# Every 125-row transfer on the SyncE queue issued as 120 rows and 5 rows

### Which function is being tuned?

```python
x = x + gcn(layernorm(x), edges)                # relu(A_norm @ (x @ W) + b)
x = x + lstm_step(layernorm(x))                 # 3 gates of 1024 x 1024, state zero
x = x + sage2(layernorm(x), edges)              # twice: h @ W_self + mean_A(h) @ W_neigh + b
x = x + moe(layernorm(x))                       # 8 experts, each x @ W_e + b_e, weighted by a softmax gate
```

### What does the change do?

`move` issues one transfer as two, rows 0 to 119 and rows 120 to 124, each adding 16 to the semaphore; all waits on these semaphores count 32 for one tile. All transfers of 125 rows on SyncE's queue go through it: edges, rows, residuals, biases, counts, stores, output. Some of the changed lines:

```diff
+WIDE = 120
+LANDED = 32
...
+            def move(to, source, landed):
+
+                sp.dma_start(to[0:WIDE], source[0:WIDE]).then_inc(landed, 16)
+                sp.dma_start(to[WIDE:P], source[WIDE:P]).then_inc(landed, 16)
...
-                sp.dma_start(xin[0][:], x_t[t]).then_inc(x_landed, 16)
+                move(xin[0][:], x_t[t], x_landed)
...
             def load_res(u, source, t, h):
 
                 if u >= 2:
-                    sp.wait_ge(stored[t % 2], 16 * (u // 2))
-                sp.dma_start(xo[t % 2][:], source[t][:, h * HALF:(h + 1) * HALF]).then_inc(res_landed[t % 2], 16)
+                    sp.wait_ge(stored[t % 2], LANDED * (u // 2))
+                move(xo[t % 2][:], source[t][:, h * HALF:(h + 1) * HALF], res_landed[t % 2])
 
             def store(u, target, t, h):
                 sp.wait_ge(out_ready, u + 1)
-                sp.dma_start(target[t][:, h * HALF:(h + 1) * HALF], xo[t % 2][:]).then_inc(stored[t % 2], 16)
+                move(target[t][:, h * HALF:(h + 1) * HALF], xo[t % 2][:], stored[t % 2])
...
-                sp.dma_start(a_16[:], counts_d[:, t * P * TILES:(t + 1) * P * TILES]).then_inc(a16_landed, 16)
+                move(a_16[:], counts_d[:, t * P * TILES:(t + 1) * P * TILES], a16_landed)
```

More of the change, by code:

```diff
@@ L303, in _ @@
         def _(sp):
+            def move(to, source, landed):
+                sp.dma_start(to[0:WIDE], source[0:WIDE]).then_inc(landed, 16)
+                sp.dma_start(to[WIDE:P], source[WIDE:P]).then_inc(landed, 16)
             sp.dma_start(gdst[:], dst_g).then_inc(edges_in, 16)
-            sp.dma_start(src_i[:], src_c).then_inc(edges_in, 16)
-            sp.dma_start(dst_i[:], dst_c).then_inc(edges_in, 16)
+            move(src_i[:], src_c, edges_in)
+            move(dst_i[:], dst_c, edges_in)
             sp.wait_ge(stat_ready, 1)
@@ L329, in load_bias @@
                     sp.wait_ge(bias_used, m)
-                sp.dma_start(bias[:], b[h * HALF:(h + 1) * HALF].partition_broadcast(P)).then_inc(bias_landed, 16)
+                move(bias[:], b[h * HALF:(h + 1) * HALF].partition_broadcast(P), bias_landed)
             def load_res(u, source, t, h):
                 if u >= 2:
-                    sp.wait_ge(stored[t % 2], 16 * (u // 2))
-                sp.dma_start(xo[t % 2][:], source[t][:, h * HALF:(h + 1) * HALF]).then_inc(res_landed[t % 2], 16)
+                    sp.wait_ge(stored[t % 2], LANDED * (u // 2))
+                move(xo[t % 2][:], source[t][:, h * HALF:(h + 1) * HALF], res_landed[t % 2])
             def store(u, target, t, h):
                 sp.wait_ge(out_ready, u + 1)
-                sp.dma_start(target[t][:, h * HALF:(h + 1) * HALF], xo[t % 2][:]).then_inc(stored[t % 2], 16)
+                move(target[t][:, h * HALF:(h + 1) * HALF], xo[t % 2][:], stored[t % 2])
             def load_a_lo(a, t):
@@ L361, in prep_loads @@
                         sp.wait_ge(ps_full, job_t(s, t - 2, 1) + 1)
-                    sp.wait_ge(stored[t % 2], 16 * ((U0[s - 1] + TILES + t) // 2 + 1))
-                    sp.dma_start(x_buf(s, t)[:], source[t]).then_inc(xin_landed[t % 2], 16)
+                    sp.wait_ge(stored[t % 2], LANDED * ((U0[s - 1] + TILES + t) // 2 + 1))
+                    move(x_buf(s, t)[:], source[t], xin_landed[t % 2])
             def acc_load(t):
-                sp.wait_ge(stored[t % 2], 16 * ((U0[3] + TILES + t) // 2 + 1))
-                sp.dma_start(acc[:, t, :], x3_t[t]).then_inc(acc_landed[t], 16)
+                sp.wait_ge(stored[t % 2], LANDED * ((U0[3] + TILES + t) // 2 + 1))
+                move(acc[:, t, :], x3_t[t], acc_landed[t])
             sp.wait_ge(counts_ready, 1)
-            sp.dma_start(counts_d, counts[:, 0:NODES * TILES]).then_inc(counts_out, 16)
+            move(counts_d, counts[:, 0:NODES * TILES], counts_out)
             sp.wait_ge(big_ready, 1)
@@ L412, in _ @@
                 if layer == 0:
-                    sp.wait_ge(counts_out, 16)
+                    sp.wait_ge(counts_out, LANDED)
                 for h in range(HALVES):
@@ L444, in _ @@
                 sp.wait_ge(ps_free, J_END - TILES + t + 1)
-                sp.dma_start(out_t[t], acc[:, t, :]).then_inc(final, 16)
-            sp.wait_ge(final, 16 * TILES)
+                move(out_t[t], acc[:, t, :], final)
+            sp.wait_ge(final, LANDED * TILES)
         @block.gpsimd
@@ L641, in adjacency @@
                     a = A0[s] + h * TILES + t
-                    expand(a, t, a_16[:], 16 * (a - A0[2] + 1),
+                    expand(a, t, a_16[:], LANDED * (a - A0[2] + 1),
                            J_STAGE[s] + FUSED + h * 3 * TILES + 2 * t - 3 if t >= 2 else None)
@@ L677, in _ @@
             V = nc.vector
-            dve.wait_ge(edges_in, 48)
+            dve.wait_ge(edges_in, 16 + 2 * LANDED)
             V.tensor_reduce(gmin[:], gdst[:], AX.X, ALU.min)
@@ L736, in beside @@
                 if q == 1:
-                    dve.wait_ge(x_landed, 16 * t + 16)
+                    dve.wait_ge(x_landed, LANDED * (t + 1))
                     V.bn_stats(bn[0][:, 0, :], xin[0][:, 0:HALF])
@@ L812, in stats @@
                 if s == 4:
-                    dve.wait_ge(acc_landed[t], 16)
+                    dve.wait_ge(acc_landed[t], LANDED)
                 else:
-                    dve.wait_ge(xin_landed[i], 16 * ((s - 1) * TILES // 2 + t // 2 + 1))
+                    dve.wait_ge(xin_landed[i], LANDED * ((s - 1) * TILES // 2 + t // 2 + 1))
                 V.bn_stats(bn[i][:, 0, :], tile[:, 0:HALF])
@@ L849, in _ @@
             for h in range(HALVES):
-                dve.wait_ge(bias_landed, 16 * (h + 1))
+                dve.wait_ge(bias_landed, LANDED * (h + 1))
                 for t in range(TILES):
@@ L862, in _ @@
                                                 tmp[t % 2][:], ALU.mult, ALU.add))
-                    dve.wait_ge(res_landed[t % 2], 16 * (u // 2 + 1))
+                    dve.wait_ge(res_landed[t % 2], LANDED * (u // 2 + 1))
                     V.scalar_tensor_tensor(xo[t % 2][:], tmp[t % 2][:], 0.0, xo[t % 2][:], ALU.max, ALU.add).then_inc(out_ready, 1)
@@ L906, in first_gate @@
                 if t == 0:
-                    dve.wait_ge(bias_landed, 16 * 3)
-                    dve.wait_ge(counts_out, 16)
+                    dve.wait_ge(bias_landed, LANDED * 3)
+                    dve.wait_ge(counts_out, LANDED)
                 pre_gate(J_LSTM + first_pass(t), t, t)
@@ L918, in _ @@
                     m = 2 + 3 * h + g
-                    dve.wait_ge(bias_landed, 16 * (m + 1))
+                    dve.wait_ge(bias_landed, LANDED * (m + 1))
                     for t in range(TILES):
@@ L947, in _ @@
                             z_low(j0 + FUSED + 2 * TILES + t, HI0[s] + FUSED + t, t)
-                    dve.wait_ge(bias_landed, 16 * (8 + 2 * layer + h + 1))
+                    dve.wait_ge(bias_landed, LANDED * (8 + 2 * layer + h + 1))
                     for t in range(TILES):
@@ L962, in _ @@
                         if layer == 0:
-                            dve.wait_ge(stored[t % 2], 16 * (u // 2))
+                            dve.wait_ge(stored[t % 2], LANDED * (u // 2))
                             V.tensor_scalar(xo[t % 2][:], tmp[t % 2][:], 0.0, None, ALU.max).then_inc(out_ready, 1)
                         else:
-                            dve.wait_ge(res_landed[t % 2], 16 * ((u - TILES * 2) // 2 + 1))
+                            dve.wait_ge(res_landed[t % 2], LANDED * ((u - TILES * 2) // 2 + 1))
                             V.tensor_tensor(out=xo[t % 2][:], in0=tmp[t % 2][:], in1=xo[t % 2][:], op=ALU.add).then_inc(out_ready, 1)
@@ L1176, in fused @@
                         else:
-                            pe.wait_ge(xin_landed[t % 2], 16 * ((s - 1) * TILES // 2 + t // 2 + 1))
+                            pe.wait_ge(xin_landed[t % 2], LANDED * ((s - 1) * TILES // 2 + t // 2 + 1))
                         for g in range(2):
```

### What did one profiled run look like?

The page is one execution under the profiler, slowest core; times in us unless marked ns, Lnnn a source line. Parts: engine busy times, 40 slices in busy tenths (PEclk is TensorE's granted clock), DMA queues, the critical chain, the costliest instruction groups (busy, mean ns, idle before and its releaser), DMA issues.

```text
span 2525.3 us, 24642 instructions
## 1 busy us (share of the span) xinstructions
PE 2274.4 (90%) x9830; PEld 1779.0 (70%) x9830; DVE 824.6 (33%) x1575; ACT 492.2 (19%) x829; POOL 439.2 (17%) x105
## 2 busy tenths in 40 slices
PE   1899775998994899989999998999999999999998
PEld 0577564776773777767877776866777777777777
DVE  6998535443343611122221215712111111111111
ACT  2896442310111221122221222200000000000000
POOL 4000102222220220210212200231222232222220
PEclk9999897999997899999999998998999999999999
DMA  3001322113112221212322223100001100000002
GB/s 92 27 33 69 97 91 102 61 53 99 42 58 92 87 80 50 76 48 96 112 74 82 69 67 127 43 34 0 34 33 45 55 33 33 33 33 33 33 33 81
DMA packets 52931, 154.27 MB, mean 61 GB/s; under 512 B 3340, under 2 KB 3797, under 8 KB 52713
## 3 DMA queue, kind: packets, MB, share of 16 engines
q1 hardware_dynamic: 36998, 90.09, 10.9%
q0 software_dynamic: 15840, 62.92, 7.2%
HBM read 124.27 MB, written 28.73 MB: 61 GB/s over the span
## 4 chain that ended last, share of the span: by engine, by line
PE 68%; DMA 18%; DVE 8%; ACT 2%; issue 2%; SPq 1%; DVEq 0%; ACTq 0%
PE ps L1053 58%; DMA x_d<-xo 7%; DMA a<-counts_d 5%; PE ps L1134 3%; PE ps L1136 2%; ACT a_hi L570 2%; PE ps L1064 2%; DMA xin<-x_d 2%; DVE hot_k L723 1%; PE ps L1249 1%; DVE counts L732 1%; DVE xo L934 1%; DMA bias<-lstm_b 1%; DVE xin L830 1%; PE ps L1166 1%
## 5 line engine op out<-in xcount | busy, mean ns | idle before, releaser
L1053 PE MATMUL ps<-w_hi,xt_hi 128*125 128x512 f32 x2560 | 1033.6, 404 | 49.5 <-DVE xt_lo L876 26.8
L1053 PE MATMUL ps<-w_lo,xt_hi 128*125 128x512 f32 x2560 | 1017.4, 397 | 0.0
L1053 PE MATMUL ps<-w_hi,xt_lo 128*125 128x512 f32 x2560 | 1015.7, 397 | 0.0
L1053 PEld LDWEIGHTS ps<-w_hi,xt_hi 128*125 128x125 f32 x2560 | 480.3, 188 | 174.5 <-issue 46.1
L1053 PEld LDWEIGHTS ps<-w_hi,xt_lo 128*125 128x125 f32 x2560 | 479.2, 187 | 121.7
L1053 PEld LDWEIGHTS ps<-w_lo,xt_hi 128*125 128x125 f32 x2560 | 479.8, 187 | 112.3
L996 DVE SCALAR_TENSOR_TENSOR acc<-ps,lg,acc 125x512 f32<-125x512 f32 x160 | 120.1, 751 | 743.4 <-PE ps L1053 742.8
L461 POOL TENSOR_TENSOR w_lo<-w_raw,w_hi 128x4096 fp32r<-128x4096 f32 x31 | 280.5, 9049 | 11.1 <-issue 8.5
L1134 PE MATMUL ps<-z_hi,a_hi 125*125 125x512 f32 x400 | 166.2, 415 | 37.1 <-ACT a_hi L570 35.4
L459 POOL CAST w_hi<-w_raw 128x4096 fp32r<-128x4096 f32 x31 | 111.9, 3609 | 313.7 <-DMA w_raw<-expert_w 137.5
L570 ACT ACTIVATE a_hi<-a 125x1250 fp32r<-125x1250 uint16 x40 | 102.6, 2565 | 326.7 <-DMA a<-counts_d 326.7
(11 more groups left out here) (138 smaller groups left out, 1425.8 us busy)
## 6 DMA issues: line engine op xcount, KB each, us to landing
w_raw<-expert_w POOLq DMA_DIRECT2D x16, 2048.0 KB, 8.6
x_d<-xo SPq DMA_DIRECT2D x60, 250.0 KB
w_raw<-lstm_w POOLq DMA_DIRECT2D x6, 2048.0 KB, 11.2
a<-counts_d SPq DMA_DIRECT2D x40, 305.2 KB
xo<-x_d SPq DMA_DIRECT2D x40, 250.0 KB
xin<-x_d SPq DMA_DIRECT2D x18, 500.0 KB
w_raw<-sage_wn POOLq DMA_DIRECT2D x4, 2048.0 KB, 10.6
w_raw<-sage_ws POOLq DMA_DIRECT2D x4, 2048.0 KB, 11.6
```

Source lines behind the costliest of these rows:

```text
L1053: last = mm(dst[0:P, :], xt[:, t, k, :], w[i][:, k, :], start=k == 0 and n == 0, stop=k == KC - 1 and n == 2)
```

### What were the times without the change?

| what | before |
|---|---|
| time, 3 runs | 2540.44 us (2537.97 to 2547.55) |
| span of the profiled execution | 2525.3 us |
| TensorE matmuls (PE) busy | 2274.4 us, 90% |
| VectorE / ScalarE / GpSimd busy | 824.6 / 492.2 / 439.2 us |
| chain that ended last | PE 68%, DMA 18%, DVE 8% |
| DMA, mean | 61 GB/s, 154.27 MB |
| SyncE's queue (q1) | 90.09 MB, 36998 packets |
| weight half `w_raw<-expert_w`, 2048 KB | lands in 8.6 us (median) |
| SyncE's wait for the last `out_rows` store | 5.8 us |

### What happened to the run time?

Run time went down by 6.7%.

With the transfers issued as 120 and 5 rows the kernel takes 2374.44 us (4 runs, 2371.57 to 2378.33), against 2543.99 us for the kernel before (4 runs, 2537.97 to 2548.66). The ratio is 0.9333, with a 95% interval of 0.9312 to 0.9354: 169.6 us less. The forecast was 2428 us, in a range whose lower end was 2385 us. The direction was right; the measured gain is half again as large as the 112 us forecast.

A forecast was written before the change was run, and what follows sets the result against it. The prediction took TensorE as the bound where it runs, its 251 us of idle time lying mostly in tile trips to HBM and back. Savings of 42, 40, 12, 10 and 8 us made 112: 2540 to 2428 us, between 2385 and 2490.

The forecast's parts named there:

- That transfers sat on about five engines, and that this set the pace: Tile trips to HBM and back: 125-row transfers set the pace, on about five of sixteen DMA engines, share 0.28 to 0.29.
- That a store or a counts load would take 3 to 4 us instead of 6.31 and 7.36: Stores and counts loads: 3 to 4 us each if 120 rows spread over fifteen engines, five-row piece and extra issue included.
- That the second issue costs some 0.3 us, and at worst makes the kernel slower: SyncE: about 0.3 us more per issue; if 120 rows don't spread wider, about 2590 us; chance of slower 0.04.
- That in GCN the handoff from a store to the next residual load would fall below TensorE's time for a tile: GCN aggregation: store-to-load handoff falls below TensorE's tile of 20 matmuls, under 5 us, and counts arrive ahead of TensorE.
- The sum: Whole kernel: the forecast savings come to 112 us, so 2540 becomes about 2428 us; the experts gain nothing.
- PE's wait for the converted counts: TensorE's waits for a_hi, the converted counts tile: of 52.0 us, about 42 go.
- PE's waits for rows, `xt_lo` and `tmp`: TensorE's waits of 36.1, 26.8 and 9.8 us behind row loads and stores: about 40 go; normalisation and conversion remain.
- other idle time of PE, both ends included: TensorE: about 12 us from smaller waits of that kind, and 8 from the first load and last store.
- busy time of PE, by the clock: GCN aggregation: about 10 us saved because the granted clock of 0.86 rises once the engine idles less.
- profiled executions against the medians, before and after: Whole kernel: the prediction's sum has no term for the profiled execution's place among the runs, counted as 0 us.

### Why the prediction had the direction right and the size wrong

The main cause is the number of DMA engines that a transfer runs on. The kernel before kept its 125-row transfers on five of sixteen engines: in its GCN aggregation no slice got past 0.3 DMA share and 134 GB/s. With 120 rows on fifteen engines slices reach 0.9 and 310 GB/s. The cause is shown by changing the row counts alone: 115 and 10 rows, with as many issues and the same waits, took 2501.75 us against 2533.49 us for the kernel before in the same set of runs, while 112 and 13 rows took 2372.79 us, as fast as 120 and 5 (2374.44 us). The small packets count the engines: 15 more per transfer for 120 and 5 rows, 10 more for 115 and 10, 24 more for 112 and 13.

**That transfers sat on about five engines, and that this set the pace.** Right. It was read from a mean DMA share of 0.28 to 0.29 with transfers in flight most of the time; the slices of the DMA view, with their flat top at 3 tenths, would have said it more firmly.

**That a store or a counts load would take 3 to 4 us instead of 6.31 and 7.36.** Right, and a little cautious for the stores: on the chain after they take 2.1 to 2.9 us, and the two counts loads left on it 2.9 and 4.3 us. The loads of whole rows, twice as large, shrank less: from 9.1 to 10.9 us down to 6.0 to 8.6 us.

**That the second issue costs some 0.3 us, and at worst makes the kernel slower.** The cost is real, and a little over the forecast: the counts load held SyncE's queue 250 ns at the median before, and 317 + 326 ns after. It doesn't show in the time, since a transfer that carries it lands 3 to 4 us sooner.

**That in GCN the handoff from a store to the next residual load would fall below TensorE's time for a tile.** It did, but its price was not paid tile by tile. The aggregation's matmuls, 20 for each tile, took 116.1 us from first to last before and 110.8 after. It was VectorE that fell behind: its last residual add started 27.4 us behind TensorE's last tile before, and 3.7 us after. TensorE paid for that at the end of the stage, when the next stage's rows had to wait for the last stores: its waits for these rows and for `xt_lo` came to 38.8 us in that stage before, and to 7.6 after.

**The sum.** Here the prediction failed: 112 us were forecast, and 169.6 measured. Three terms were too small: the waits for rows, the busy time by the clock, and the place of the profiled execution among the runs, which was put at nothing though the span of 2525.3 us and the median were known to differ by 15 us. Term by term, from the two traces:

| term | forecast | measured |
|---|---|---|
| PE's wait for the converted counts | 42 | 37.2 (52.0 to 14.8) |
| PE's waits for rows, `xt_lo` and `tmp` | 40 | 58.2 (72.7 to 14.5) |
| other idle time of PE, both ends included | 20 | 26.8 |
| busy time of PE, by the clock | 10 | 26.5 (2274.4 to 2247.9) |
| profiled executions against the medians, before and after | 0 | 20.9 |

The first four make 148.7 us, the difference of the two spans. In the first, the counts loads kept what was promised: behind them PE's wait fell from 35.4 to 1.8 us. The other 16.6 us lay in GCN, where the counts are on the chip already, and 13.0 of them stayed.

The term mis-sized most among the waits is that for rows (`xin`), for the low part of the transposed rows (`xt_lo`) and for a half tile under work (`tmp`): it was said that normalisation and conversion would remain, and they hardly do. Those vector instructions were late because VectorE, which runs them, was held up by residuals: it waited 113.1 us for them in GCN and LSTM before, and 11.4 after. Spreading the residual loads and stores alone brought the wait for `xt_lo` from 26.8 to 11.7 us; spreading only the other transfers left it at 26.6; with both it is gone at that line. The wait was named for the vector instruction that ended it, and its cause lay in the DMA ahead of that.

The clock term was put in the wrong place. It was looked for in the GCN aggregation alone, where the mean granted clock is 0.86. That mean counts idle time too. In that stage and the rows behind it the clock stood at the lower of its two levels (1.2 of 2.4 GHz) for 61.4 us, but TensorE was busy in only 27.3 of them; after, in 24.1 of 27.3 us. So the busy time of the same 840 matmuls fell there by only 1.9 us (198.4 to 196.5), though the mean clock went from 0.88 to 0.94. The other 24.6 us came from the stages after it, 6.5 of them in the second half of the LSTM, where the clock rose from 0.89 to 0.99, and from 2.8 to 5.0 in each stretch of the graph layers, where it stood at 0.95 to 0.99 already. Over the whole kernel TensorE worked at the lower level for 126.5 us before and 77.5 us after. With 0.43 us from one matmul to the next there, against 0.23 us at the higher level, an estimate is that these 49.0 us account for about 23 of the 26.5 us.

The last 20.9 us come from no stage of the traces: the kernel before ran between 2526 and 2549 us in eleven runs, and the profiled execution, with a span of 2525.3 us, is at the fast end of that, 18.7 us under the median from which the measured gain counts; the one after, with 2376.6 us, is 2.2 us above its median. Why the kernel before varies by 0.9% between runs, and the one after by 0.3% (2371.57 to 2378.33), is open. In seven runs of the kernel before, the granted clock falls from 0.960 to 0.955 as the span grows from 2524.7 to 2540.6 us; which of the two is the cause is not shown.

**Which transfers matter.** The prediction took the store-to-load handoff of the half tiles as the heart of GCN, and the counts load as its own term. Spread alone, the residuals and stores give 94.0 us, and all the others alone 100.8; together in the same set of runs, with 112 and 13 rows, 160.7. So the savings overlap. Part of that shows: with the residuals and stores spread alone, the counts loads of the chain fell from 7.4 to 5.1 to 6.5 us without being touched, and some stretches have no idle time of TensorE left to give twice. How the 34 us of overlap divide between the two is not shown.

### What carries over to other kernels?

When a tile has a row count with few divisors, look at the DMA share while transfers are in flight: here a flat top at 0.3 came from transfers on five engines, and splitting off a few rows so that the rest divides by 15 or 16 cost one more issue each. Before adding up the waits that a faster transfer removes, follow each one back through the vector instruction that it is named for, since part of those belongs to the DMA too. When a saving is expected from the clock, count the time in which TensorE is busy at the lower level, and not the mean granted clock, which counts idle time too. And take the saving from the median of several runs and the profile's place among them, not from the profiled execution alone.

### What did the runs show of the hardware that was not expected?

Two issues cost more than twice one: SyncE's issue of a counts load held its queue 250 ns at the median as one transfer of 125 rows, and 317 ns and 326 ns as two. The tile view, before (line, engine, operation, durations in ns min/median/max, first and last start):

```profile
L355 SPq DMA_DIRECT2D a<-counts_d x40: 249/250/517, 880.4 to 1513.4; - x40
```

After:

```profile
L308 SPq DMA_DIRECT2D a<-counts_d x40: 316/317/891, 787.0 to 1371.0; - x40
L309 SPq DMA_DIRECT2D a<-counts_d x40: 299/326/1319, 787.3 to 1371.3; - x40
```

Naming a part of the tile is not what makes the first of them dearer. In the run that split the tiles as 115 and 10 rows, the issue of 115 rows cost as little as that of the whole tile:

```profile
L308 SPq DMA_DIRECT2D a<-counts_d x40: 249/250/258, 874.9 to 1490.0; - x40
```

With 112 and 13 rows the issue of 112 rows took 304 ns at the median. The second issue took 326 ns with 5 rows, 388 ns with 10 and 402 ns with 13. What sets these prices was not separated.

Five engines topped out at 127 to 134 GB/s in the GCN aggregation of the kernel before, about 26 GB/s each; this estimate is the flat top divided by five. The Trainium skill, "DMA: Bandwidth & Descriptors", section "Specifications", gives about 27 GiB/s (29 GB/s) per engine; this trace shows a little less.
